# Scores from q and block-diagonal keys in four 32-row products, the turn ahead of the projection, and routing in groups of 3, 3 and 2

### Which function is being tuned?

```python
def layer(x, ctx):                      # x (2, 512, 128), ctx (2, 32, 128)
    q = heads(layernorm(x) @ Wq.T); k = heads(ctx @ Wk.T); v = heads(ctx @ Wv.T)
    s = einsum('bhqd,bhkd->bhqk', q, k) / sqrt(8)
    p = softmax(where(tril, s, -inf))               # 16 heads x 32 keys
    x = x + einsum('bhqk,bhkd->bhqd', p, v).merge() @ Wo.T + bo
    f = layernorm(x)                                 # 1024 tokens
    expert = argmax(f @ centroids.T)
    alpha = sigmoid(sum(f * centroids[expert]))
    y = f + relu(norm(f, expert) @ W1[expert].T + b1) @ W2[expert].T + b2
    return x + alpha * y + (1 - alpha) * f
```

### Which lines change?

The query product is taken by itself (`qs`), with weights centred by a product with a centring matrix. Keys and values of both batches are spread into blocks in one VectorE instruction (`kvblk`), 32 rows for each group of four heads. A tile's scores are four products of 32 rows, each into a bank of its own; the scores of one tile are held at a time. The turn of the next tile is issued after a tile's projection, ahead of the next scores; there is one bank for it. The values are folded in products of 32 rows, and copied by one instruction. The experts are chosen in groups of 3, 3 and 2 tiles; the rows are written in parts of 6 and 2 tiles, and the ranks are counted in the same parts. The memset of the filler moves to GpSimd, and weights move between the input blocks.

```diff
+GROUPS = ((0, 3), (3, 6), (6, 8))
+PARTS = ((0, 6), (6, 8))
+TURNED = 7
...
         # scalar
+            act.wait_ge(s_wqp, 1)
+            nc.scalar.copy(wqc[:, :], ps[:, 5, 0:D]).then_inc(s_wqc, 1)
+            act.wait_ge(s_q, 1)
+            nc.scalar.copy(qs[:, 0:P], ps[:, 7, 0:P]).then_inc(s_qs, 1)
+            act.wait_ge(s_q, 2)
+            nc.scalar.copy(qs[:, P:T], ps[:, 6, P:T]).then_inc(s_qs, 1)
+            act.wait_ge(s_cent, 1)
+            nc.scalar.copy(cfs[:, CF["gap"]:CF["gap"] + E], ps[:, 5, D:YW]).then_inc(s_cents, 1)
+            act.wait_ge(s_woc, 1)
+            nc.scalar.copy(pbs[:, PB["cen"]:PB["cen"] + E], ps[:, 5, YW:YW + E]).then_inc(s_wocs, 1)
             act.wait_ge(s_ve, B)
             nc.scalar.activation(sd[:, :], ve[:, :], ACT.Sqrt, scale=1.0 / SCALE ** 2).then_inc(s_sd, 1)
             nc.scalar.activation(tiny[:, 2:3], tiny[:, 0:1], ACT.Exp)
+            act.wait_ge(s_q, 3)
+            nc.scalar.copy(qs[:, T:], ps[:, 7, :]).then_inc(s_qs, 1)
...
             weigh(0)
-            copy_vw(0)
+            act.wait_ge(s_vwp, 1)
+            nc.scalar.copy(vw[:, :, :, :], ps[:, 4:8, 0:B * YW].rearrange("p c (b n) -> p c b n", b=B)).then_inc(s_vw, 1)
             weigh(1)
-            copy_vw(1)
-            weigh(2)
-            for n in range(NT - 1):
+            for n in range(NT - 2):
                 copy_pt(n)
-                if n + AHEAD < NT:
-                    weigh(n + AHEAD)
+                weigh(n + 2)
+            copy_pt(NT - 2)
...
         # vector
-            def spread(out, cols, sem):
-                nc.vector.tensor_tensor(out, cols.unsqueeze(1).to_broadcast([P, H, KV]),
-                                        hmask.unsqueeze(2).to_broadcast([P, H, KV]), ALU.mult).then_inc(sem, 1)
+            def spread_kv():
+                dve.wait_ge(s_kv, 1)
+                dve.wait_ge(s_pa, 16)
+                kv = ps[:, 4, 0:2 * B * KV].rearrange("p (a k) -> p a k", k=KV)
+                nc.vector.tensor_tensor(kvblk[:, :, :, :], kv.unsqueeze(2).to_broadcast([P, 2 * B, HC, KV]),
+                                        hmask.unsqueeze(1).unsqueeze(3).to_broadcast([P, 2 * B, HC, KV]),
+                                        ALU.mult).then_inc(s_kvblk, 1)
+            score = ps[:, 0:C, 0:P].rearrange("p c (h k) -> p c h k", k=KV)
...
-            center_wq()
-            spread_keys(0)
+            spread_kv()
             stats(0)
-            spread_keys(1)
             stats(1)
+            shift(0)
             dve.wait_ge(s_sd, 1)
             nc.vector.reciprocal(rs[:, :], sd[:, :]).then_inc(s_rs, 1)
-            shift(0)
-            spread_values(0)
             shift(1)
-            spread_values(1)
-            norms(0)
-            shift(2)
...
-            for n in range(1, NT):
+            for n in range(NT):
                 norms(n)
                 if n + 2 < NT:
                     shift(n + 2)
-                if n == TB + 1:
+                if n == 4:
                     choose(0)
+            choose(1)
             scales(0)
-            choose(1)
+            choose(2)
...
         # tensor
             def scores(n):
                 b, k = divmod(n, TB)
+                if k == 0:
+                    pe.wait_ge(s_qs, 1 if b == 0 else 3)
...
+                if n >= 1:
+                    pe.wait_ge(s_sub, n)
+                for c in range(C):
+                    r = slice(c * KV, (c + 1) * KV)
+                    last = mm(ps[:, c, 0:P], qs[r, n * P:(n + 1) * P], kvblk[r, b, :, :].rearrange("p h k -> p (h k)"),
+                              start=True, stop=k > 0)
...
+            for b in range(B):
+                for c in range(C):
+                    r = slice(c * KV, (c + 1) * KV)
+                    last = mm(ps[:, 4 + c, b * YW:(b + 1) * YW],
+                              kvblk[r, B + b, :, :].rearrange("p h k -> p (h k)"), wo_ext[r, :], start=True, stop=True)
+            last.then_inc(s_vwp, 1)
             scores(2)
+            turn(0)
...
             for n in range(NT):
-                if n + AHEAD < NT:
-                    scores(n + AHEAD)
-                turn(n)
-                residual(n)
+                if n + 3 < NT:
+                    scores(n + 3)
                 project(n)
-            rank_batch_0()
+                if n + 1 < NT:
+                    turn(n + 1)
+            rank_early()
```

More of the change, by code:

```diff
@@ L33 @@
 NOBODY = 4096
-PA = dict(wk=0, ctx=128, hmask=192)
-PA_W = 208
-PQ = dict(wv=0, wq=128)
+PQ = dict(wq=0, center=128)
 PQ_W = 256
+PA = dict(wk=0, ctx=128, hmask=192, wv=196)
+PA_W = 324
 PB = dict(wo=0, wot=128, cen=256, gam=264, bet=272, b1=280, bo=312)
 PB_W = 313
-CF = dict(ident=0, gap=128, center=136, desc=264, code=272, expert=280, slot=288, row=304)
-CF_W = 305
+CF = dict(ident=0, gap=128, desc=136, code=144, expert=152, slot=160, row=176)
+CF_W = 177
 CM = dict(ident=0, causal=128)
@@ L47 @@
 CB_W = 384
[L48 to L50 removed]
+GROUPS = ((0, 3), (3, 6), (6, 8))
+PARTS = ((0, 6), (6, 8))
+TURNED = 7
 def xattn_moe(nc, x, xt, pa, pq, pb, cf, cm, cb, b2, w1, w2, out):
     rows = nc.dram_tensor("token_rows", [B * T, ROW], F32, kind="Internal").ap()
[L55 removed]
+    row_tiles = rows.rearrange("(t p) d -> p t d", p=P)
     out_rows = out.rearrange("b t d -> (b t) d")
@@ L180, in xattn_moe, with y_of, ranks @@
         CREDIT = 2
+        def y_of(n):
+            bank, place = (5 + n // 3, n % 3) if n < 6 else (n - 3, 0)
+            return ps[:, bank, place * YW:(place + 1) * YW]
+        def ranks(k):
+            first, end = PARTS[k]
+            return ps[:, 2 * k, 0:(end - first) * E].rearrange("p (t e) -> p t e", e=E)
+        ranks_all = ps[:, 2, 0:3 * E].rearrange("p (t e) -> p t e", e=E)
         block = ctx.enter_context(nc.Block())
@@ L194, in _ @@
             sp.dma_start(w2s[:, :, :], w2).then_inc(s_w2, 16)
[L196 to L199, removed]
+            for k, (first, end) in enumerate(PARTS):
+                sp.wait_ge(s_paya, k + 1)
+                sp.wait_ge(s_za, k + 1)
+                if k == 1:
                     sp.wait_ge(s_zd, 1)
-                sp.dma_start(row_tiles[b], pay[:, b * TB:(b + 1) * TB, :]).then_inc(s_written, 16)
+                sp.dma_start(row_tiles[:, first:end, :], pay[:, first:end, :]).then_inc(s_written, 16)
         @block.gpsimd
         def _(pool):
+            nc.gpsimd.memset(filler[:, :], 0.0).then_inc(s_filler, 1)
             nc.gpsimd.memset(tiny[:, :], 1.0).then_inc(s_const, 1)
@@ L221, in _ @@
                                         rden[:, n, :].unsqueeze(2).to_broadcast([P, H, KV]), ALU.mult).then_inc(s_pn, 1)
[L222 to L226, removed]
+            for k, (first, end) in enumerate(PARTS):
+                t = slice(first, end)
+                pool.wait_ge(s_nmr, k + 1)
+                nc.gpsimd.tensor_tensor(ratio[:, t], r2[:, 0, t], sd2[:, 1, t], ALU.mult).then_inc(s_pool, 1)
                 nc.gpsimd.tensor_copy(pay[:, t, D + 1], mv2[:, t, 0])
-                nc.gpsimd.tensor_tensor(pay[:, t, D + 2], r2[:, b, 0, :], mx[:, t], ALU.mult)
-                pool.wait_ge(s_pool, b + 1)
-                nc.gpsimd.tensor_tensor(pay[:, t, D], ratio[:, t], sd2[:, b, 1, :], ALU.add).then_inc(s_paya, 1)
+                nc.gpsimd.tensor_tensor(pay[:, t, D + 2], r2[:, 0, t], mx[:, t], ALU.mult)
+                pool.wait_ge(s_pool, k + 1)
+                nc.gpsimd.tensor_tensor(pay[:, t, D], ratio[:, t], sd2[:, 1, t], ALU.add).then_inc(s_paya, 1)
             pool.wait_ge(s_blank, 1)
@@ L291, in weigh @@
                                      scale=rs[:, n:n + 1]).then_inc(s_exp, 1)
[L293 to L297, removed]
             def copy_pt(n):
@@ L302, in copy_pt, with std2, make_z @@
                     act.wait_ge(s_y, n - 1)
-                nc.scalar.copy(pt[:, n % 2, :], ps[:, TBANK[n % 2], :]).then_inc(s_pt, 1)
+                nc.scalar.copy(pt[:, n % 2, :], ps[:, TURNED, :]).then_inc(s_pt, 1)
             weigh(0)
-            copy_vw(0)
+            act.wait_ge(s_vwp, 1)
+            nc.scalar.copy(vw[:, :, :, :], ps[:, 4:8, 0:B * YW].rearrange("p c (b n) -> p c b n", b=B)).then_inc(s_vw, 1)
             weigh(1)
-            copy_vw(1)
-            weigh(2)
-            for n in range(NT - 1):
+            for n in range(NT - 2):
                 copy_pt(n)
-                if n + AHEAD < NT:
-                    weigh(n + AHEAD)
+                weigh(n + 2)
+            copy_pt(NT - 2)
             nc.scalar.activation(tiny[:, 1:2], tiny[:, 0:1], ACT.Sqrt)
[L316 to L326, removed]
+            def std2(k):
+                act.wait_ge(s_u2, len(GROUPS) - 1 + k)
+                t = slice(*PARTS[k])
+                nc.scalar.activation(sd2[:, :, t], u2[:, :, t], ACT.Sqrt).then_inc(s_sd2, 1)
+            def make_z(k, tiles):
+                act.wait_ge(s_nmr, k + 1)
+                for n in tiles:
+                    last = nc.scalar.activation(pay[:, n, 0:D], y_of(n)[:, 0:D], ACT.Identity,
```

(172 more changed lines are left out.)

87 lines of the change are left out of this document (28 added, 59 removed).

### What did one profiled run look like?

The page is one execution under the profiler, slowest core; times in us unless marked ns, Lnnn a source line. Parts: engine busy times, 40 slices in busy tenths (PEclk is TensorE's granted clock), DMA queues, the critical chain, the costliest instruction groups (busy, mean ns, idle before and its releaser), DMA issues.

```text
span 94.6 us, 1772 instructions
## 1 busy us (share of the span) xinstructions
PE 71.2 (75%) x474; PEld 53.7 (57%) x475; DVE 59.2 (63%) x194; ACT 46.1 (49%) x102; POOL 43.1 (46%) x56
## 2 busy tenths in 40 slices
PE   4967849898898884786959188999997699999000
PEld 1431427456576673762233076999996599997000
DVE  1327799988567794159995056587872687886200
ACT  0602375835235431972802169888695498722000
POOL 4005200453441208021105877778777787766720
PEclk9999999999999999999999999999999999999965
DMA  1999999800000000003300121121100000100000
GB/s 26 300 321 375 431 443 436 381 7 0 0 7 0 3 0 0 0 0 113 116 1 7 34 50 34 39 48 40 31 27 24 25 28 17 45 7 18 0 0 0
DMA packets 4567, 8.13 MB, mean 86 GB/s; under 512 B 906, under 2 KB 3636, under 8 KB 4304
## 3 DMA queue, kind: packets, MB, share of 16 engines
q1 hardware_dynamic: 3120, 6.53, 18.6%
q0 software_dynamic: 960, 1.07, 4.7%
q10 hardware_dynamic: 480, 0.44, 1.5%
HBM read 7.44 MB, written 1.52 MB: 95 GB/s over the span
## 4 chain that ended last, share of the span: by engine, by line
PE 33%; DVE 22%; DMA 13%; issue 12%; ACT 8%; POOL 3%; ACTq 1%; DVEq 1%; SPq 1%; POOLq 0%
PE ps L828 9%; PE ps L735 8%; PE ps L820 7%; DMA zl<-token_rows,idx 6%; DMA xs<-in_x 6%; ACT pt L303 4%; PE ps L693 4%; PE ps L718 3%; DVE hs L620 2%; DVE sh L439 2%; POOL out L250 2%; DVE nm L436 2%; DVE row_oh L482 2%; DVE fb L627 2%; ACT t L350 1%
## 5 line engine op out<-in xcount | busy, mean ns | idle before, releaser
L242 POOL DMA_INDIRECT zl<-token_rows,idx x15 | 15.4, 1030 | 9.6 <-DVE idx L592 5.3
L250 POOL DMA_INDIRECT out<-fin,idx x15 | 14.9, 996 | 5.4 <-issue 4.5
L220 POOL TENSOR_TENSOR pn<-pr,rden 128x512 f32<-128x512 f32 x8 | 8.3, 1048 | 19.4 <-DVE rden L445 19.4
L820 PE MATMUL ps<-zts,w1c 128*128 128x128 f32 x120 | 16.2, 278 | 1.0 <-DVE zts L612 0.9
L828 PE MATMUL ps<-w2s,hts 128*128 x120 | 15.9, 277 | 1.0 <-ACT hts L356 0.7
L820 PEld LDWEIGHTS ps<-zts,w1c 128*128 128x128 f32 x120 | 14.6, 191 | 1.5 <-DVE zts L612 1.2
L828 PEld LDWEIGHTS ps<-w2s,hts 128*128 128x128 f32 x120 | 14.5, 192 | 1.5 <-issue 1.5
L620 DVE TENSOR_TENSOR hs<-ps,pbs 128x512 f32<-128x512 f32 x15 | 10.2, 683 | 4.0 <-PE ps L820 3.7
L343 ACT COPY w1c<-w1s 128x512 f32 x15 | 9.2, 613 | 6.8 <-issue 3.7
L735 PE MATMUL ps<-vw,pt 128*128 128x136 f32 x64 | 9.6, 292 | 3.6 <-ACT pt L303 3.6
L667 PE MATMUL ps<-filler 128*128 128x512 bf16 x40 | 11.2, 429 | 1.2 <-DVE filler L447 1.2
(11 more groups left out here) (118 smaller groups left out, 92.6 us busy)
## 6 DMA issues: line engine op xcount, KB each, us to landing
w1s<-in_w SPq DMA_DIRECT2D x1, 2048.0 KB, 11.2
w2s<-in_w SPq DMA_DIRECT2D x1, 2048.0 KB, 15.4
token_rows<-pay SPq DMA_DIRECT2D x2, 262.0 KB, 3.1
xts<-in_xt SPq DMA_DIRECT2D x2, 256.0 KB, 4.9
xs<-in_x SPq DMA_DIRECT2D x2, 256.0 KB, 6.1
b2b<-in_b SPq DMA_DIRECT2D x1, 512.0 KB, 7.0
zl<-token_rows,idx POOLq DMA_INDIRECT x15, 2.5
out<-fin,idx POOLq DMA_INDIRECT x15
```

The costliest lines, as they stand in the source:

```text
L220: nc.gpsimd.tensor_tensor(pn[:, n % 2, :, :], pr[:, n % 3, :, :], rden[:, n, :].unsqueeze(2).to_broadcast([P, H, KV]), ALU.mult).then_inc( ...
L242: nc.gpsimd.indirect_dma_start(out=zl[:, n % LANES, :], out_offset=None, in_=rows, in_offset=bass.IndirectOffsetOnAxis(ap=idx[:, n:n + 1], ...
L250: nc.gpsimd.indirect_dma_start(out=out_rows, out_offset=bass.IndirectOffsetOnAxis(ap=idx[:, n:n + 1], axis=0), in_=fin[:, n, :], in_offset ...
L820: last = mm(ps[:, par, c * P:(c + 1) * P], w1c[:, par, c * P:(c + 1) * P], zts[:, par, :], start=True, stop=True)
```

### What were the times without the change?

| What | us |
|---|---|
| median of three runs (lowest, highest) | 96.31 (96.26, 99.28) |
| the profiled execution | 96.43 |
| its span | 94.6 |
| VectorE waits for the first half of x, until | 7.6 |
| first projection, start | 19.16 |
| last projection, start | 40.55 |
| choice of the second batch, start | 41.78 |
| first gather of rows, start | 50.54 |

### Faster or slower?

The edit saved 4.2% of the run time.

The changed kernel takes 92.38 us (median of four runs, 91.63 to 92.55), the kernel before beside it 96.37: a ratio of 0.958 with a 95% interval of 0.953 to 0.963, some 4.0 us faster. The forecast was 90.2 us. Ratios, and the single times given further on, leave out executions that were disturbed.

What follows compares the result with a forecast made beforehand. The prediction took a ring between TensorE and ScalarE (projection, scores, turn, copy; 3.16 us a tile) to bound the kernel from the first projection on. 96.3 - 4.1 (loop) - 1.6 (start) - 0.4 (after) = 90.2 us, range 88.2 to 93.0.

Steps and rivals of the forecast that it cites:

- start of the first projection: Ahead of the loop: three spreads of 0.60 us leave the path, some of 1.8 us comes back, 1.6 us saved.
- first to last projection, starts: Attention loop: seven periods of 2.3 us plus about 1.2 us delay make 17.3 us against 21.4, 4.1 us saved.
- last projection to the first gather, starts: After the loop: last choice has two tiles instead of four, VectorE normalises one instead of two, 0.4 us saved.
- first gather to the end: Expert stage: stays the same, nothing saved.
- the clock was taken as 1.00 in the sum: Attention stage: the summed times assume TensorE's granted clock stays at 1.00, as in the profile before.
- a way to end slower: Attention stage: small products leave TensorE idler, clock halves, period near 3.9 us, kernel about 100 us; chance of slower 0.05.
- the single score bank: Ahead of the first projection: with ScalarE's extra copies, it gives back some of the 1.8 us, leaving 1.6 saved.
- The period: Attention loop, per tile: falls from 3.16 to 2.3 us if the small products overlap, nearer 2.7 if they run in sequence.
- The choice: VectorE's first choice of experts, between tiles of the loop: delays it by about 1.2 us.
- the order: Attention loop: turn put before the scores, so the 0.59 us copy runs while TensorE does scores and residual.

### Why was the prediction right in direction and range, and 2 us too low?

The forecast was 90.2 us within 88.2 to 93.0; measured were 92.38, against 96.37 before. Each term, with the changed kernel, and the changed kernel with 12 filler products (their results are read by nothing) in TensorE's idle stretches ahead of the first turn, which takes 90.2 to 90.5 us:

| Saved, us | forecast | changed kernel | with fillers |
|---|---|---|---|
| start of the first projection | 1.6 | 1.17 | 2.53 |
| first to last projection, starts | 4.1 | 2.10 | 3.27 |
| last projection to the first gather, starts | 0.4 | 0.54 | 0.54 |
| first gather to the end | 0 | 0.19 | -0.14 |
| sum | 6.1 | 4.00 | 6.20 |

**The main cause of the outcome.** The attention stage ends earlier: its last projection starts at 37.28 us instead of 40.55, 3.27 of the 4.00 us of the span. The first projection starts earlier, with three spreads off the path and the statistics of x begun 0.90 us sooner, and the loop's period falls from 3.16 to about 2.3 us, with the scores in small products that run side by side and the turn moved ahead. From the last projection to the first gather, where the last choice now has two tiles, 0.54 us are saved; no run takes this term apart. Part of the gain is lost again: TensorE's granted clock was at half from about 13.7 to 20.5 us. With the idle stretches filled the clock stayed at 1.00 there, the last projection started at 34.75, and the span fell from 90.6 to 88.4 us: the fall costs 2.2 us. A kernel with the same fillers, and six more behind the sort, repeats the first four intervals between projections to the hundredth (9.28 us, where the changed kernel takes 10.44), but its first projection starts at 17.10 and not 16.63: about half a microsecond of the 2.2 may be the spread of the start. That kernel as a whole took 91.6 to 92.2 us, which its clock explains only in part.

**The step that failed: the clock was taken as 1.00 in the sum.** The prediction knew the mechanism, but only as a way to end slower, by a whole stage at half, with the small products as its reason. What came is a fall of some 7 us that begins ahead of the loop: the banks hold the scores of one tile, so TensorE stands idle from 9.6 to 11.5 us until VectorE has emptied them, is about half busy after it, and the clock falls just where the first tiles are turned and projected (2.02 us instead of 1.17). The prediction had the single score bank as a small delay of the start, not as idle time that the clock would answer. The Trainium skill, "TensorE: Matmul & The Clock Gate", Part 1, says that the default state is throttled and that activity releases it; the runs with and without fillers agree.

**The period was right.** Projection, turn and copy were forecast to set 2.3 us in place of 3.16, if the small products overlap. They do, the eight instructions of a tile's scores taking 0.50 us, and projections at full clock and away from the choice start 2.25 to 2.36 us apart.

**The choice was mis-sized.** The first choice of experts was to delay the loop by 1.2 us; it delays it by 1.94 (an interval of 4.24 beside 2.30). VectorE needs 1.93 us for it and has little slack to absorb it, being busy 5.67 of 6.20 us in the tiles ahead of it (21.0 to 27.2 us). Even with the clock held the loop saves 3.27 instead of 4.1.

**The start was undersized.** 1.6 us were forecast; with the clock held it is 2.53, or 2.06 in the second profile with these fillers. A term was left out: the statistics of x start at 6.73 us instead of 7.63, 0.90 earlier, and nothing waits for the first half of x any more, in any profile of the changed kernel or of its variants; the statistics start right behind the combined spread. Another 0.55 come from the first turn standing ahead of the scores. The errors in the start and in the choice nearly cancel, and that the kernel with fillers lands on the forecast is luck to that extent.

**How much is the order, how much the rest.** The prediction told the loop mainly as the turn moved ahead so that the copy hides. At an even clock that order is worth 1.3 us, measured twice: the kernel before with the turn ahead alone, and a filler at the choice, starts its last projection at 39.23 instead of 40.55; and the changed kernel with fillers loses 0.76 us in the loop and 0.55 at the start when the old order is put back. The 0.76 is small because the choice takes most of it: in the first four of the seven intervals between projections, ahead of the choice, the order gains 2.33 us (11.61 to 9.28), and in the last three it gives back 1.57 (7.27 to 8.84), as VectorE then has little time left for the choice. The other 4.5 of the 5.8 us that the attention gains at an even clock are the rest of the change. With the old order the loop still falls from 21.39 to 18.88 us: the period is 2.89 instead of 3.16, and the choice of three tiles, one tile earlier, no longer stands out (intervals of 2.66 and 2.31 around it, where the kernel before had one of 3.66). The start, the small products and the groups of 3, 3 and 2 were not separated from one another.

**The order alone, without a filler, made the kernel slower** (ratio 1.024, 1.007 to 1.042, with single times of 97.32 and 98.60 us beside 96.21 to 97.52): TensorE then waited 2.28 us at the choice, the clock fell, and the last projection started at 41.09. A faster loop that only meets a longer wait can lose its gain to the clock.

### What carries over to other kernels?

When a change lets TensorE finish sooner, look where it will then wait, and take the granted clock in the next stage as a term of the sum: here one idle stretch of 1.9 us, with half-busy work after it, cost about 2.2 us, and a dozen filler products brought it back. When a ring of engines is shortened, the work that stood in its slack becomes visible: the choice on VectorE, though it takes three tiles instead of four, went from a delay of 1.35 us (an interval of 3.66 beside 2.31) to 1.94. Compare orders of issue at an even clock, or the clock decides the comparison.

### What did the hardware show that was not expected?

The clock does not follow the code alone: two kernels with the same instructions up to 42 us and the same wait of 1.72 us at the first choice ran on at 1.00 in one profile and at 0.55 to 0.59 in the other. The clock also falls for some microseconds among the first expert slots, at 51 to 54 us in the changed kernel after waits of 1.61 and 0.79 us for gathered rows, while the kernel before, in its profile, kept 1.00 after waits of 2.16 and 0.28 us there; longer filler ahead of it did not prevent it. What this fall costs is open. The kernel before took 96.21 and 96.27 us in two executions with a mean clock of 0.981 and 0.982, and 96.97 to 97.52 in three with 0.957 and 0.958, but where the clock fell in these was not recorded; with the turn moved ahead in the kernel before and the clock held up to the experts, the fall is there and the time from the first gather to the end is 44.87 us instead of 44.06, while with the turn moved ahead alone it is 44.12, with the fall too. Single times of one kernel spread accordingly; the changed kernel's four range over 0.9 us, and the shortest, 91.63, has the highest mean clock (0.93 against 0.914).
